# Value projections of two blocks moved from the prologue into attention block 0

## Chip, cores and metric

One core of a Trainium2 chip runs the whole kernel. The metric is the device time of one execution in microseconds; the time before is the median of three runs.

## What is computed

One transformer layer with adaptive layer norm, on x of 2 batches x 1024 tokens x 256 features. Six modulation rows come from a condition. Attention has 16 query heads and 8 key and value heads of 16 features; the feed-forward part has ternary weights, quantised in groups of 64.

```
mod = (silu(c) @ wmod).reshape(2, 6, 1, -1)       # sa, ca, ga, sb, cb, gb
h = layernorm(x) * (1 + ca) + sa
q, k, v = h @ wq.T, h @ wk.T, h @ wv.T
x = x + ga * (softmax(q k^T / 4) v) @ wo.T
h = layernorm(x) * (1 + cb) + sb
gate, up = split(h @ ternary(w_gate_up).T)
x = x + gb * rms_norm(silu(gate) * up) @ ternary(w_proj).T
```

## The kernel before

The 2048 tokens are four blocks of 512 queries (`BQ`); blocks 0 and 1 are batch 0, blocks 2 and 3 are batch 1. The order of every engine is written out by hand; engines meet in semaphores, and a wait holds everything behind it on its engine.

**The prologue** projects the four blocks one after the other. For block i TensorE (PE) makes q in two groups, turns the normalised x of block i + 1 (`turn_x`), makes k, sums the squares of q per head (L851), and makes the values in four tiles (L857) with the sums of the squares of k (`norms_of_k`, L812) between the second tile and the third. ScalarE (ACT) modulates the turned x of the next block into h (L676), stores the high part of each group (L691) and its square (L694), and copies the values out of their bank into `v_all` (L698). h lies in two buffers that alternate, `h_t` and `attn_t`. VectorE (DVE) takes the low part of each group (`split_low`, L1329), the largest norms (L1323) and, in block 3, sums of magnitudes of the first two thirds of the feed-forward weights (L1350). At the end DVE makes a flag from all norms (`make_flag`): it says whether a path with wider operands is needed, which with these inputs is not taken. PE turns the widths in for it (L877), turns wo (L872), and each of PE, DVE and SyncE reads the flag and branches. ACT copies the turned wo (L704). Three products without use (`REST_FLAG`, L880) stand ahead of PE's branch.

**Attention block 0** follows (`turn(0, False, ...)`), 32 units: four quads of heads by eight tiles of 128 keys. A unit has two score products in pairs (L913), two exponentials over 1024 columns (L715), which are numbered 2u and 2u + 1 in unit u, and four weighings of the values with them (L926), two units later (`LAG`). In block 0 the scores go round three banks, so PE can be three exponentials ahead. The eight units of a quad gather in one bank; DVE takes it (`take_quad`, units 9, 17 and 25) before PE may begin the next.

Beside that, block 0 prepares the feed-forward weights. DVE quantises three matrices of 128x2048 in five operations each, at the units in `AT_QUANTISE`: 0 takes magnitudes, 1 compares with the cut and takes the signs, 2 multiplies, 3 joins, 4 forms the result. The bank `misc` is used in turn, each use waiting (`misc_start`) until DVE has read the one before: the gate's rows (`spread_gate`), the turned largest weights (`turn_top`, L996), the bounds (`spread_bounds`), and six lots of turned weights (`turn_weights`, L1015 and L1022, read by L1640 and L1643). From block 1 on, attention runs beside the feed-forward part of the block before. The end works off the last block.

Of the kernel before, what the change touches and what calls it, by code (L numbers as in the profile page):

```python
# [37 lines left out]
P = 128  # L38
HEAD_DIM = 16
HEADS = 16  # L40
# [44 lines left out]
def adaln_layer(nc, x, wq, wk, wv, wo, w_gate_up, w_proj, cond, wmod, out):  # L85
# [26 lines left out]
    with ExitStack() as ctx:  # L112
# [104 lines left out]
        h_bufs = [h_t, attn_t]  # L217
# [63 lines left out]
        v_copied = sem("v_copied")  # L281
        split_made = sem("split_made")
# [70 lines left out]
        FIRST_GATE, FIRST_TOP, FIRST_BOUNDS = 0, 2, 4  # L353
        FIRST_W = (1, 3, 5, 6, 7, 8)
        MISC0 = 3 + W_TURNS
# [29 lines left out]
        REST_WEIGHTS, REST_FLAG, REST_LN2, REST_H2 = 14, 3, 21, 4  # L385
# [9 lines left out]
        NORM_SQUARED = (NORM_FREE / NORM_SLACK) ** 2  # L395

# [255 lines left out]
        def _(act):  # L652
# [17 lines left out]
            def modulate(i):  # L670

                for c in range(KC):
                    act.wait_ge(x_turned, KC * i + c + 1)
                    if i >= 2 and c == 0:
                        act.wait_ge(projected, 4 * (i - 1))
                    nc.scalar.activation(h_bufs[i % 2][:, c, :], xt_ps[:, c, :], ACT.Identity,  # L676
# [5 lines left out]
            for i in range(BLOCKS):  # L682
                e, b = i % 2, i // 2
                for grp in range(3):
# [3 lines left out]
                    act.wait_ge(projected, 4 * i + grp + 1)  # L688
                    if i >= 2 and grp == 0:
                        act.wait_ge(split_stored[e], 16 * STORES * (i // 2))  # L690
                    nc.scalar.activation(splits[e][:, grp, 0, :], src, ACT.Copy)  # L691
# [3 lines left out]
                act.wait_ge(projected, 4 * i + 4)  # L695
# [66 lines left out]
        def _(pe):  # L762
# [56 lines left out]
            for i in range(BLOCKS):  # L819
                for grp in range(3):  # L820
# [12 lines left out]
                    for c in range(KC):  # L833
# [3 lines left out]
                        ins = mm(dst, lhs, h_bufs[i % 2][:, c, :], start=(c == 0), stop=(c == KC - 1))  # L837
# [15 lines left out]
                if i:  # L853
                    pe.wait_ge(v_copied, i)
                for t in range(QT):
                    for c in range(KC):
                        ins = mm(v_ps[:, t * P:(t + 1) * P], h_bufs[i % 2][:, c, t * P:(t + 1) * P], wv_t[:, c, :],  # L857
                                 start=(c == 0), stop=(c == KC - 1))
# [4 lines left out]
                    elif t == 1:  # L863
                        norms_of_k(i)


            pe.wait_ge(h_made, KC * BLOCKS)
# [869 lines left out]
```

## Time and profile before

| | us |
|---|---|
| median of three runs | 411.43 |
| lowest, highest | 411.39, 413.3 |
| the profiled execution | 411.15 |
| its span in the trace | 409.3 |
| prologue, up to the first scores of block 0 | 54.4 |
| block 0, up to the first scores of block 1 | 60.7 |
| blocks 1 to 3 and the end | 194.1 |

Over the span PE is busy 95%, ACT 75%, DVE 71%. Times in the trace are microseconds from the start of the span. A row of the timeline gives start, length, engine, line, operation, output and inputs, and in brackets how long the engine was idle ahead of it and what ended that. Rows of PE often have a length that reaches into the next row, as ends are modelled and products overlap; the distance from one start to the next is the better measure of what an operation costs there. ACT's exponentials overlap in the same way.

### The profile page before, as it was taken

What the parts mean: (1) busy time and instruction counts of PE and PEld (TensorE: products, weight loads), DVE (VectorE), ACT (ScalarE), POOL (GpSimd) and SP (SyncE); (2) the same over time, 40 slices, a digit from 0 to 9 for tenths busy, and PEclk for the clock granted to TensorE, in tenths of its full rate; (3) what the DMA queues carried; (4) which work ended last, traced back from release to release, by engine and by line L of the source; (5) the groups of instructions that cost most, each with busy time, mean ns of one, the idle gap of its engine ahead of it and who ended that gap; (6) DMA issues with size and microseconds to landing.
All of it is one profiled execution on the core that took longest, in us unless ns stands there. A gap on an engine that the chain in (4) does not pass through costs nothing.

```text
span 409.3 us, 7352 instructions
## 1 busy us (share of the span) xinstructions
PE 388.2 (95%) x2752; PEld 170.1 (42%) x2752; DVE 288.9 (71%) x689; ACT 307.6 (75%) x385; POOL 88.2 (22%) x128
## 2 busy tenths in 40 slices
PE   7999979999999999999999999999999999999994
PEld 7665522113232344443323443433324434346463
DVE  4977879995526667668666676676656756768995
ACT  2546489999988978878979788789797887841760
POOL 3044000000000044343100442432004425310330
PEclk9999989999999999999999999999999999999995
DMA  7944963000000202020300000002000000000001
GB/s 245 358 157 148 276 157 121 0 21 21 1 21 0 60 0 60 2 58 2 111 0 21 2 21 2 19 2 71 2 0 2 2 0 2 2 26 2 26 3 54
DMA packets 17799, 21.23 MB, mean 52 GB/s; under 512 B 2016, under 2 KB 15072, under 8 KB 17760
## 3 DMA queue, kind: packets, MB, share of 16 engines
q1 hardware_dynamic: 16480, 18.62, 15.0%
q0 software_dynamic: 480, 1.57, 1.1%
q10 hardware_dynamic: 800, 0.53, 0.4%
q8 instruction: 24, 0.39, 0.4%
q14 instruction: 15, 0.12, 0.1%
HBM read 13.90 MB, written 6.82 MB: 51 GB/s over the span
## 4 chain that ended last, share of the span: by engine, by line
PE 74%; ACT 11%; DVE 8%; issue 4%; DMA 2%; SPq 0%; DVEq 0%; ACTq 0%
PE pv L926 23%; PE scores L913 12%; PE ffn L966 12%; ACT probs L715 10%; PE ffn L980 6%; PE scores L837 4%; PE scores L1119 2%; PE ffn L857 2%; PE pv L837 2%; DMA w_gu_t<-in_L_attn_wv_dram 2%; PE misc L943 1%; PE ffn L943 1%; PE ffn L1131 1%; PE misc L1131 1%; PE pv L1076 1%
## 5 line engine op out<-in xcount | busy, mean ns | idle before, releaser
L715 ACT ACTIVATE probs<-scores 128x1024 f32<-128x1024 f32 x235 | 229.6, 1040 | 34.6 <-PE scores L913 34.1
L926 PE MATMUL pv<-probs,v_all 128*32 128x512 f32 x1024 | 137.5, 609 | 1.1 <-DVE pv_squares L1508 0.5
L913 PE MATMUL scores<-q_wide_op,k_wide_op 48*128 48x512 f16 x470 | 81.9, 386 | 6.3 <-ACT probs L715 4.0
L913 PEld LDWEIGHTS scores<-q_wide_op,k_wide_op 48*128 48x128 f16 x470 | 19.7, 93 | 92.9 <-ACT probs L715 63.6
L1549 DVE SCALAR_TENSOR_TENSOR w_neg<-w_pos,ffn 128x256 f32<-128x256 f32 x48 | 20.2, 421 | 45.8 <-ACT w_pos L719 45.5
L966 PE MATMUL ffn<-w_stage,w_gu_t 128*128 128x256 f16 x384 | 50.2, 274 | 1.4 <-DVE w_stage L1271 0.8
L966 PEld LDWEIGHTS ffn<-w_stage,w_gu_t 128*128 128x128 bf16 x384 | 33.7, 97 | 38.0 <-issue 33.0
L624 POOL TENSOR_TENSOR w_neg<-w_pos 128x256 f32<-128x256 f32 x42 | 27.4, 653 | 85.1 <-DVE w_pos L1552 85.1
L621 POOL TENSOR_TENSOR w_neg<-w_pos 128x256 f32<-128x256 f32 x6 | 4.0, 668 | 160.1 <-DVE w_pos L1552 107.5
L926 PEld LDWEIGHTS pv<-probs,v_all 128*32 128x32 f32 x1024 | 20.3, 108 | 40.1 <-issue 34.4
L1271 DVE TENSOR_TENSOR w_neg<-w_pos,w_neg 128x256 f16<-128x256 f32 x48 | 34.4, 716 | 1.6
L625 POOL TENSOR_TENSOR w_neg<-w_neg 128x256 f32<-128x256 f32 x42 | 33.1, 787 | 3.3
L980 PE MATMUL ffn<-w_pr_t,w_neg 128*128 128x256 bf16 x192 | 29.0, 274 | 0.0
L719 ACT ACTIVATE w_pos<-ffn,tanh_scale 128x256 f32<-128x256 f32 x48 | 22.9, 476 | 7.6 <-PE ffn L966 7.6
L1552 DVE SCALAR_TENSOR_TENSOR w_pos<-w_neg,hid_scale,ffn 128x256 f32<-128x256 f32 x48 | 23.1, 481 | 1.7
L715 ACT ACTIVATE probs<-ffn 128x1024 f32<-128x1024 f32 x21 | 23.3, 1111 | 0.6 <-PE ffn L913 0.6
L980 PEld LDWEIGHTS ffn<-w_pr_t,w_neg 128*128 128x128 f16 x192 | 16.9, 98 | 6.2 <-issue 2.0
L1508 DVE STREAM_TRANSPOSE pv_squares<-pv 128x512 f32<-128x512 f32 x16 | 11.4, 711 | 10.9 <-PE pv L926 10.7
L1119 PE MATMUL scores<-w_stage,w_gu_t 128*128 128x512 f16 x64 | 15.2, 380 | 1.0 <-DVE probs L1687 1.0
L1270 DVE CAST w_neg<-w_pos 128x256 f16<-128x256 f32 x48 | 14.1, 294 | 1.7
L768 PE MATMUL pv<-ident 128*128 128x128 f32 x78 | 11.6, 319 | 1.6 <-POOL ident L564 1.6
L768 PEld LDWEIGHTS pv<-ident 128*128 128x128 f32 x78 | 11.4, 234 | 1.6 <-POOL ident L564 1.6
(227 smaller groups left out, 436.6 us busy)
## 6 DMA issues: line engine op xcount, KB each, us to landing
q_wide_op<-q_scratch SPq DMA_DIRECT2D x32, 96.0 KB, 2.3
k_wide_op<-k_scratch SPq DMA_DIRECT2D x16, 192.0 KB, 3.6
x_sb<-_attn_hidden_states_dram SPq DMA_DIRECT2D x4, 512.0 KB, 8.6
w_stage<-in_L_ffn_w_gate_up_dram SPq DMA_DIRECT2D x2, 1024.0 KB, 14.0
q_scratch<-probs SPq DMA_DIRECT2D x8, 256.0 KB, 2.7
out_dram<-w_stage POOLq DMA_DIRECT2D x6, 256.0 KB, 2.7
w_bf<-in_L_wmod_dram SPq DMA_DIRECT2D x1, 1024.0 KB, 9.2
q_scratch<-probs SPq DMA_DIRECT2D x8, 128.0 KB, 3.2
```

The source lines that it names most:

```text
L624: steps.then(nc.gpsimd.tensor_tensor(hid_sq, hid[:, s % 2, :], hid[:, s % 2, :], ALU.mult))
L625: nc.gpsimd.tensor_tensor(sq_sum[:, half, :], sq_sum[:, half, :], hid_sq, ALU.add).then_inc(hid_squared, 1)
L715: nc.scalar.activation(probs[:, u % RING, p], scores_bank(i, u, p)[:], ACT.Exp).then_inc(probs_made, 1)
L768: mm(pv_ps[:, 0:P], ident[:], ident[:], start=True, stop=True)
L837: ins = mm(dst, lhs, h_bufs[i % 2][:, c, :], start=(c == 0), stop=(c == KC - 1))
L913: ins = mm(scores_bank(i, u, p)[:, e, :], k_op[rows, 2 * g + p, kt * P:(kt + 1) * P], q_op[rows, i % 2, 2 * g + p, :], start=True, stop=True)
L926: ins = mm(pv_ps[32 * h:32 * h + 32, :], v_all[:, i // 2, g, kt, h // 2, :], probs[:, u % RING, h // 2, h % 2, :], start=(kt == 0), stop=( ...
L966: ins = mm(gu_ps[:, gu, :], w_gu_t[:, c, gu * H + hc * P:gu * H + (hc + 1) * P], h2[:, c, part, half * HALF:(half + 1) * HALF], start=(c = ...
L980: ins = mm(pj_ps[:, t, :], hid_parts[:, s % 2, part, t * P:(t + 1) * P], w_pr_t[:, hc, :], start=(hc == 0 and part == 0 and t == 0), stop= ...
L1119: ins = mm(scores_ps[s % 2][:, gu, :], w_gu_t[:, c, gu * H + s * P:gu * H + (s + 1) * P], h2[:, c, part, :], start=((c, part) == first), s ...
L1271: v.tensor_tensor(parts[1], src, parts[0], ALU.subtract).then_inc(signal, 1)
L1552: v.scalar_tensor_tensor(hid[:, k, :], silu_g, hid_scale[:], gu_ps[:, 1, :], ALU.mult, ALU.mult).then_inc(hid_made, 1)
```

## The change

The values of blocks 1 and 2 (`LATE_VALUES`) are no longer made in the prologue but in block 0, one tile of 128 tokens per unit: block 1's in units 0 to 3, block 2's in units 10, 12, 14 and 16. They go through the `misc` bank, and DVE copies them into `v_all` behind its operations of units 2 and 18; ACT's copies of these two blocks are gone. Block 1's h gets a buffer of its own, since it is read later now. The gate moves from unit 6 to 5, its copy from 12 to 7, the largest weights from 22 to 24, the bounds from 24 to 26, the scales from 26 to 28 and the turned weights to units 23, 25, 27, 29, 30 and 31. PE's weighing of the keys of block 1 in quad 0 waits for the first copy.

```diff
-        h_bufs = [h_t, attn_t]
+        h_bufs = [h_t, end_x1[:].rearrange("p t d -> p (t d)").rearrange("p (c t) -> p c t", c=KC), h_t, attn_t]
...
-        FIRST_GATE, FIRST_TOP, FIRST_BOUNDS = 0, 2, 4
-        FIRST_W = (1, 3, 5, 6, 7, 8)
+        FIRST_VALUES, FIRST_GATE, FIRST_TOP, FIRST_BOUNDS = (0, 2), 1, 4, 6
+        FIRST_W = (3, 5, 7, 8, 9, 10)
...
-        AT_GATE, AT_GATE_COPY = 6, 12
-        AT_TOP, AT_BOUNDS, AT_MAKE = 22, 24, 26
-
-        AT_QUANTISE = ((0, 1, 2, 3, 4), (6, 7, 8, 10, 11), (13, 14, 17, 18, 19))
+        AT_GATE, AT_GATE_COPY = 5, 7
+        AT_TOP, AT_BOUNDS, AT_MAKE = 24, 26, 28
+        LATE_VALUES, AT_VALUES, AT_VALUES_COPY = (1, 2), ((0, 1, 2, 3), (10, 12, 14, 16)), (2, 18)
+
+        AT_QUANTISE = ((0, 1, 2, 3, 4), (6, 7, 9, 10, 11), (13, 17, 17, 18, 19))
...
-        AT_W = (21, 23, 25, 27, 29, 31)
+        AT_W = (23, 25, 27, 29, 30, 31)
...
+                    last = i == BLOCKS - 1 and grp == 2
+                    if not last:
+                        nc.scalar.activation(splits[e][:, grp, 0, :], src, ACT.Copy)
...
                     nc.scalar.activation(squares[:, grp, :], src, ACT.Square).then_inc(squares_made, 1)
-                act.wait_ge(projected, 4 * i + 4)
+                    if last:
+                        nc.scalar.activation(splits[e][:, grp, 0, :], src, ACT.Copy).then_inc(last_k_high, 1)
+                if i in LATE_VALUES:
+                    continue
+                act.wait_ge(projected, products_until(i) + 4)
...
-                if i:
-                    pe.wait_ge(v_copied, i)
+                if i == BLOCKS - 1:
+                    norms_of_k(i)
+                if i in LATE_VALUES:
+                    norms_of_k(i)
+                    continue
+                if early.index(i):
+                    pe.wait_ge(v_copied, early.index(i))
...
+            pe.wait_ge(wide_made, 1)
+            turn_in(qn_ps[0:1, 0:HEADS], wide[:], ident[0:HEADS, 0:HEADS]).then_inc(flag_turned, 1)
             pe.wait_ge(h_made, KC * BLOCKS)
...
-            pe.wait_ge(wide_made, 1)
-            turn_in(qn_ps[0:1, 0:HEADS], wide[:], ident[0:HEADS, 0:HEADS]).then_inc(flag_turned, 1)
-            pe.wait_ge(v_copied, BLOCKS)
-            for _ in range(REST_FLAG):
-                mm(v_ps[:, 0:P], ident[:], ident[:], start=True, stop=True)
-            pe.wait_ge(wo_copied, B)
+            def value_tile(n, t):
+
+                if t == 0 and FIRST_VALUES[n]:
+                    misc_start(FIRST_VALUES[n])
+                i = LATE_VALUES[n]
+                for c in range(KC):
+                    ins = mm(misc_ps[:, t * P:(t + 1) * P], h_bufs[i][:, c, t * P:(t + 1) * P], wv_t[:, c, :],
+                             start=(t == 0 and c == 0), stop=(c == KC - 1), skip_group_check=True)
+                if t == QT - 1:
+                    ins.then_inc(misc_made, 1)
...
+                elif u == 1:
+                    pe.wait_ge(wo_copied, B)
...
+                if i == 0 and g == 0 and kt == QT and 1 in LATE_VALUES:
+                    pe.wait_ge(misc_free, FIRST_VALUES[0] + 1)
...
+                    elif any(u in at for at in AT_VALUES):
+                        n = [u in at for at in AT_VALUES].index(True)
+                        value_tile(n, AT_VALUES[n].index(u))
...
-            pe.wait_ge(v_copied, BLOCKS)
+            pe.wait_ge(v_copied, len(early))
...
-                    for r in range(2):
-                        sum_magnitudes(r, FIRST_GROUPS)
+                    sum_magnitudes(0, LAST_GROUPS)
+                    sum_magnitudes(1, FIRST_GROUPS)
...
-                    if i == BLOCKS - 1 and grp < 2:
-                        sum_magnitudes(grp, LAST_GROUPS)
+                    if i == BLOCKS - 2 and grp == 1:
+                        dve.wait_ge(stage_free, 1)
+                        sum_magnitudes(0, FIRST_GROUPS)
+                    if i == BLOCKS - 1 and grp == 0:
+                        sum_magnitudes(1, LAST_GROUPS)
...
+            def copy_values(n):
+
+                dve.wait_ge(misc_made, FIRST_VALUES[n] + 1)
+                i = LATE_VALUES[n]
+                for t in range(QT):
+                    ins = v.tensor_copy(v_all[:, i // 2, :, QT * (i % 2) + t, :, 0:HEAD_DIM],
+                                        misc_ps[:, t * P:(t + 1) * P].rearrange("p (g v c) -> p g v c", g=QUADS, v=2))
+                ins.then_inc(misc_free, 1)
...
+                    if u in AT_VALUES_COPY:
+                        copy_values(AT_VALUES_COPY.index(u))
```

In the order of PE, from block 2's products for k to block 3's first products (`pv` is the bank that k borrows, `ffn` the bank of the values and of the norms of q, `misc` that of the norms of k). Before:

```order
L837 MATMUL pv<-h_t,wk_t 128x512 x2
L851 MATMUL ffn<-probs,q_heads 16x512 x2
L857 MATMUL ffn<-wv_t,h_t 128x128 x4
L812 MATMUL misc<-probs,k_heads 16x512
L857 MATMUL ffn<-wv_t,h_t 128x128 x4
L837 MATMUL scores<-attn_t,wq_t 128x512 x4
```

After:

```order
L851 MATMUL pv<-h_t,wk_t 128x512 x2
L865 MATMUL ffn<-probs,q_heads 16x512 x2
L826 MATMUL misc<-probs,k_heads 16x512
L851 MATMUL scores<-attn_t,wq_t 128x512 x4
L851 MATMUL pv<-attn_t,wk_t 128x512 x2
```

The eight products for the values are gone from both sides of the norms of k. The first units of block 0 on PE, from the first scores on (three banks, named `scores` and `ffn`). Before:

```order
L913 MATMUL scores<-q_wide_op,k_wide_op 128x512 x2
L913 MATMUL ffn<-q_wide_op,k_wide_op 128x512 x2
L913 MATMUL scores<-q_wide_op,k_wide_op 128x512 x4
L913 MATMUL ffn<-q_wide_op,k_wide_op 128x512 x2
L926 MATMUL pv<-probs,v_all 32x512 x4
```

After:

```order
L940 MATMUL scores<-q_wide_op,k_wide_op 128x512 x2
L940 MATMUL ffn<-q_wide_op,k_wide_op 128x512 x2
L903 MATMUL misc<-wv_t,end_x 128x128 x2
L940 MATMUL scores<-q_wide_op,k_wide_op 128x512 x4
L903 MATMUL misc<-wv_t,end_x 128x128 x2
L940 MATMUL ffn<-q_wide_op,k_wide_op 128x512 x2
L955 MATMUL pv<-probs,v_all 32x512 x4
```

A tile of two products now stands behind the scores of each of the first units. DVE around the second quad of block 0 (`pv_squares` is where the quad goes, `w_pos` and `w_neg` are the quantising operations). Before:

```order
L1442 TENSOR_SCALAR w_pos<-w_bf 128x2048
L1444 TENSOR_TENSOR w_pos<-w_pos,w_cut 128x2048
L1445 TENSOR_SCALAR w_neg<-w_bf 128x2048
L1508 STREAM_TRANSPOSE pv_squares<-pv 128x512
L1510 RECIPROCAL inv_den<-pv_squares 128x16
L1511 TENSOR_TENSOR attn<-pv_squares,inv_den 128x16x16
L1514 STREAM_TRANSPOSE attn_t<-attn 128x512
L1447 TENSOR_TENSOR w_pos<-w_pos,w_scale 128x2048
L1449 TENSOR_TENSOR w_neg<-w_neg,w_pos 128x2048
L1451 TENSOR_TENSOR w_neg<-w_neg,w_bf 128x2048
```

After:

```order
L1480 TENSOR_SCALAR w_pos<-w_bf 128x2048
L1555 STREAM_TRANSPOSE pv_squares<-pv 128x512
L1557 RECIPROCAL inv_den<-pv_squares 128x16
L1558 TENSOR_TENSOR attn<-pv_squares,inv_den 128x16x16
L1561 STREAM_TRANSPOSE attn_t<-attn 128x512
L1482 TENSOR_TENSOR w_pos<-w_pos,w_cut 128x2048
L1483 TENSOR_SCALAR w_neg<-w_bf 128x2048
L1485 TENSOR_TENSOR w_pos<-w_pos,w_scale 128x2048
L1487 TENSOR_TENSOR w_neg<-w_neg,w_pos 128x2048
L1498 COPY v_all<-misc 128x4x2x16 x4
L1489 TENSOR_TENSOR w_neg<-w_neg,w_bf 128x2048
```

The quad now stands ahead of the compare and the signs, and four copies of values stand behind the fourth operation.

## Rows read from the trace of the kernel before

**Rows 1.** Stretches: length, busy us (count) of PE, PEld, DVE, ACT, POOL, clock, DMA share, GB/s

```profile
34.10:43.20 9.10, 9.10 (x42) 5.12 (x41) 6.17 (x11) 5.38 (x12) 0.89 (x1) 1.00 0.51 149
...
64.40:74.00 9.60, 9.11 (x74) 2.61 (x72) 9.26 (x12) 9.60 (x12) 0.00 (x0) 1.00 0.08 24
```

**Rows 2.** Timeline (columns as told above), end of block 2's projection, PE and ACT

```profile
40.86 1.16 PE L857 MATMUL ffn<-wv_t,h_t 128*128 128x128 f32 x8
40.93 0.59 ACT L694 ACTIVATE probs<-pv 128x512 bf16<-128x512 f32 x1
...
41.95 0.38 PE L812 MATMUL misc<-probs,k_heads 128*16 128x512 bf16 x1
...
42.26 1.16 PE L857 MATMUL ffn<-wv_t,h_t 128*128 128x128 f32 x8
...
43.26 3.60 PE L837 MATMUL scores<-attn_t,wq_t 128*128 128x512 f32 x8
```

**Rows 3.** Timeline, from DVE's block 2 to the first exponential

```profile
37.25 0.68 DVE L1329 TENSOR_TENSOR probs<-scores,probs 128x512 f16<-128x512 f32 x1
...
43.36 2.32 DVE L1350 TENSOR_REDUCE w_sum<-w_bf 128x16 f32<-128x1024 bf16 x2
...
49.10 0.59 ACT L694 ACTIVATE probs<-pv 128x512 bf16<-128x512 f32 x1
...
50.43 1.16 PE L857 MATMUL ffn<-wv_t,attn_t 128*128 128x128 f32 x8
...
51.63 0.79 ACT L698 ACTIVATE v_all<-ffn 128x128 f32<-128x128 f32 x4 [1.93 <-PE ffn L857]
...
52.18 0.14 DVE L1342 TENSOR_REDUCE wide<-sq_prod 16x1 f32<-16x2 f32 x1
52.27 1.12 ACT L704 ACTIVATE wo_g<-scores 128x512 f32<-128x512 f32 x2
...
52.80 0.14 DVE L1345 TENSOR_SCALAR flag<-flag_f 1x1 int32<-1x1 f32 x1
...
54.43 0.39 PE L913 MATMUL scores<-q_wide_op,k_wide_op 48*128 48x512 f16 x2 [1.00 <-issue]
...
54.94 1.02 ACT L715 ACTIVATE probs<-scores 128x1024 f32<-128x1024 f32 x1 [1.55 <-PE scores L913]
```

**Rows 4.** Timeline, PE at the gate in unit 6, and two exponentials

```profile
66.35 1.16 PE L889 MATMUL misc<-ident,gate_spread 128*128 128x128 f32 x8
...
67.44 0.39 PE L913 MATMUL scores<-q_wide_op,k_wide_op 48*128 48x512 f16 x2
...
67.76 1.07 PE L926 MATMUL pv<-probs,v_all 128*32 128x512 f32 x8
...
71.02 1.95 ACT L715 ACTIVATE probs<-scores 128x1024 f32<-128x1024 f32 x2
```

**Rows 5.** Timeline, second quad, largest and turned weights, exponentials 31 and 64

```profile
82.81 2.29 DVE L1444 TENSOR_TENSOR w_pos<-w_pos,w_cut 128x2048 bf16<-128x2048 bf16 x1
...
83.67 1.21 ACT L715 ACTIVATE probs<-ffn 128x1024 f32<-128x1024 f32 x1
...
86.46 0.72 DVE L1508 STREAM_TRANSPOSE pv_squares<-pv 128x512 f32<-128x512 f32 x1 [0.75 <-PE pv L926]
...
96.81 0.27 PE L996 MATMUL misc<-ident,w_most 128*2 128x128 f32 x1 [0.64 <-DVE w_gu_t L1640]
...
115.17 0.39 PE L913 MATMUL scores<-q_wide_op,k_wide_op 48*128 48x512 f16 x2
...
115.81 1.04 ACT L715 ACTIVATE probs<-scores 128x1024 f32<-128x1024 f32 x1
```

**Rows 6.** Stretches (PE alone, clock, DMA), and the timeline's stopped exponential

```profile
54.40:57.40 3.00, 1.68 (x14) 1.00 0.86 236
57.40:61.40 4.00, 4.00 (x22) 0.57 1.10 224
...
61.80 1.02 ACT L715 ACTIVATE probs<-ffn 128x1024 f32<-128x1024 f32 x1 [0.34 <-PE ffn L913]
```

More of the change, by code:

```diff
@@ L281, in adaln_layer @@
         v_copied = sem("v_copied")
+        last_k_high = sem("last_k_high")
         split_made = sem("split_made")
@@ L384, in adaln_layer @@
         AT_LAST_PJ = 30
-        REST_WEIGHTS, REST_FLAG, REST_LN2, REST_H2 = 14, 3, 21, 4
+        REST_WEIGHTS, REST_LN2, REST_H2 = 14, 21, 4
         MOD_ATTN, MOD_REST = (0, 1), (2, 5, 3, 4)
@@ L395, in adaln_layer, with products_until @@
         NORM_SQUARED = (NORM_FREE / NORM_SLACK) ** 2
+        early = [i for i in range(BLOCKS) if i not in LATE_VALUES]
+        def products_until(i):
+            return 3 * i + sum(n < i for n in early)
         def quad_loads(i):
@@ L674, in modulate @@
                     if i >= 2 and c == 0:
-                        act.wait_ge(projected, 4 * (i - 1))
-                    nc.scalar.activation(h_bufs[i % 2][:, c, :], xt_ps[:, c, :], ACT.Identity,
+                        act.wait_ge(projected, products_until(i - 1))
+                    nc.scalar.activation(h_bufs[i][:, c, :], xt_ps[:, c, :], ACT.Identity,
                                          bias=mod_cols[:, 0, c, i // 2:i // 2 + 1],
@@ L687, in _ @@
                     src = q_ps[:, grp, :] if grp < 2 else k_ps[:]
-                    act.wait_ge(projected, 4 * i + grp + 1)
+                    act.wait_ge(projected, products_until(i) + grp + 1)
                     if i >= 2 and grp == 0:
                         act.wait_ge(split_stored[e], 16 * STORES * (i // 2))
-                    nc.scalar.activation(splits[e][:, grp, 0, :], src, ACT.Copy)
+                    last = i == BLOCKS - 1 and grp == 2
+                    if not last:
+                        nc.scalar.activation(splits[e][:, grp, 0, :], src, ACT.Copy)
                     if i and grp == 0:
@@ L836, in _ @@
                         lhs = wq_t[:, c, grp * P:(grp + 1) * P] if grp < 2 else wk_t[:, c, :]
-                        ins = mm(dst, lhs, h_bufs[i % 2][:, c, :], start=(c == 0), stop=(c == KC - 1))
+                        ins = mm(dst, lhs, h_bufs[i][:, c, :], start=(c == 0), stop=(c == KC - 1))
                         if c == KC - 1:
@@ L862, in _ @@
                         modulation_rest(2 * KC + t)
-                    elif t == 1:
+                    elif t == 1 and i < BLOCKS - 1:
                         norms_of_k(i)
+            pe.wait_ge(wide_made, 1)
+            turn_in(qn_ps[0:1, 0:HEADS], wide[:], ident[0:HEADS, 0:HEADS]).then_inc(flag_turned, 1)
             pe.wait_ge(h_made, KC * BLOCKS)
@@ L1163, in wide_operands @@
             def wide_operands():
+                pe.wait_ge(wo_copied, B)
                 for i in range(BLOCKS):
@@ L1177, in wide_operands @@
                             lhs = wq_t[:, c, grp * P:(grp + 1) * P] if grp < 2 else wk_t[:, c, :]
-                            ins = mm(dst, lhs, h_t[:, c, :], start=(c == 0), stop=(c == KC - 1))
+                            ins = mm(dst, lhs, attn_t[:, c, :], start=(c == 0), stop=(c == KC - 1))
                         ins.then_inc(gen_projected, 1)
@@ L1328, in split_low @@
                 dve.wait_ge(squares_made, 3 * i + grp + 1)
+                if i == BLOCKS - 1 and grp == 2:
+                    dve.wait_ge(last_k_high, 1)
                 v.tensor_tensor(splits[i % 2][:, grp, 1, :], src, splits[i % 2][:, grp, 0, :],
@@ L1621, in turn @@
                             scales(r)
-                        if u in units:
-                            quantise(r, units.index(u))
+                        for op, at in enumerate(units):
+                            if u == at:
+                                quantise(r, op)
+                    if u in AT_VALUES_COPY:
+                        copy_values(AT_VALUES_COPY.index(u))
                     if u == AT_GATE_COPY:
```

8 lines of the change are left out of this document (4 added, 4 removed).

## Prediction, made before the changed kernel was run

> **What bounds the kernel now.** I read the table of stretches first, then the timeline of the projections, then the chain through attention block 0. In the table [rows 1] the reader is to see that TensorE (PE) is busy for 9.10 of 9.10 us in the projection of block 2, while ScalarE (ACT) and VectorE (DVE) are not full: the projections are PE's. In block 0 ACT is the full engine: 9.60 of 9.60 us from 64.40, with PE busy 9.11. An exponential follows the last one after 0.904 us (two from 71.02 take 1.95, of which the second alone is 1.04 [rows 4]): number 0 starts at 54.94, number 31 at 83.67, number 64 (the first of block 1) at 115.81 [rows 3, 5]. 64 steps of 0.904 are 57.86 us and the stretch takes 60.87, so ACT loses only 3.0 us in block 0. PE needs 0.32 us per pair of score products and 1.0 for the weighing (66.35, 67.44, 67.76 in [rows 4]: 0.32 from the scores to what follows). That is 1.64 us per unit, or 1.55 where two score pairs meet, against ACT's 1.81. So work taken out of the projections leaves a full engine, and work put into block 0 meets one that has 0.2 us per unit to spare: that is what the sum has to weigh.
>
> **The prologue.** (a) At the end of block 2's projection PE starts the first half of the values at 40.86, ACT's square of k ends at 40.93 + 0.59 = 41.52, the norms of k run at 41.95, the second half at 42.26 and block 3's first product at 43.26 [rows 2]. Without the values the norms of k can start 0.05 after the square, at 41.57, and the next product 0.31 later (the step from 41.95 to 42.26), at 41.88: 1.38 us earlier, not the 2.2 us that PE spends on the values, because the wait for the square takes part of their place. Block 1 has the same pattern and gives 1.37. Block 3's first product then starts at 43.26 - 2.75 = 40.51.
>
> (b) Next late is DVE. Its split of block 2's first q stays at 37.25, behind the normalised rows; from there I add its steps, start to start in the trace: 0.60 for a split or a reduction of norms, 1.16 for a sum of magnitudes (2.32 for two [rows 3]). The sum that moves into block 2 runs while DVE waits for the square of k, so it costs nothing; without that wait it would cost 1.16. The split of k follows the square at 41.52 - 1.37 = 40.15. Behind it stand two reductions, two sums, a split, a sum, a split, two reductions (the last 0.71) and the flag's steps (1.07 up to 52.32): 0.60 + 1.20 + 2.28 + 0.60 + 1.13 + 0.60 + 1.31 + 1.07 = 8.8, which ends the widths at 48.97 instead of 52.18 + 0.14 = 52.32. PE arrives together: the square of k, at 49.10 + 0.59 before [rows 3], comes 2.75 earlier and 0.5 more because it now runs ahead of the high part, so it ends at 46.45; norms of k at 46.50, values from 46.81 to 48.9. So the flag (0.62 after the widths: 52.32 to 52.80 + 0.14 [rows 3]) is made at 49.6.
>
> (c) PE's first scores came 1.04 us after the last wait ahead of the branch, the copy of wo that ended at 52.27 + 1.12 = 53.39 [rows 3]. That wait moves behind the branch; ahead of it stays ACT's copy of block 3's values, which ends at 46.81 + 1.09 + 1.99 = 49.89 (1.99 is 50.43 to 51.63 + 0.79 [rows 3]). The three idle products go too. First scores at 49.89 + 1.04 = 50.93 instead of 54.43, **3.5 us earlier**. The ends of this term are 49.6 + 1.04, if only the flag holds, and 50.15 + 1.04, if PE first has to finish the turns of wo: 50.6 to 51.2. What moves with it: SP's stores of k and the loads of quads 2 and 3 stand behind the same split and come as much earlier; ACT's copies of wo end near 51.0, before the first exponential at 51.45.
>
> **Block 0 up to the largest weights.** (d) A tile of values is half of the eight gate products, which hold PE for 1.09 us (66.35 to 67.44 [rows 4]): 0.55 us, eight times. In units 0 and 1 PE waits anyway: it is busy 1.68 of 3.00 us from 54.40 [rows 6]. By unit 5, where the gate now stands, I take PE to be 0.5 us behind, so the gate stops ACT for 0.64 us instead of 0.14. The stop of 0.52 at 61.80 [rows 6] comes from the low clock (0.57 from 57.40) and I take it to be gone, since the tiles fill the idle time ahead of it. Number 31 then starts at 51.45 + 28.02 + 0.76 = 80.2 instead of 83.67.
>
> (e) The second quad: DVE took it 2.79 us after number 31 started (86.46 [rows 5]). In units 10 to 17 PE needs 4 x 2.19 + 4 x 1.55 = 14.96 us against ACT's 14.46, so it is up to 0.7 us late there: quad at 80.2 + 2.79 + 0.7 = 83.7. DVE is ready for it at 82.81 - 3.3 (its start moves with the flag) + 0.85 (one copy) + 0.3 (a wait for the first quad) = 80.7 and idles 3 us; that idle time is the cover of the first copy. From the quad to the product that turns the largest weights it was 86.46 to 96.81, 10.35 us, all of it DVE's work, and PE waited 0.64 for it [rows 5]. Two things are added to it: the compare with its sign step, 2.93, which ran ahead of the quad (82.81 [rows 5]), and the copy of block 2's values, 0.85. So the largest weights come at 83.7 + 14.1, **at 97.85**: 1.0 later than before, though the block started 3.5 earlier.
>
> The copy is not in the trace as DVE would do it. Four ACT copies of this shape took 0.79 us together [rows 3]; four operations of DVE on 128x512 would be 4 x 0.68 = 2.7 (the split at 37.25 [rows 3]). I take 0.85, near the row of the same shape, and keep 2.7 for the range. The Trainium skill (VectorE: DVE Perf Modes, the section on the TRN2 errata) states a fixed part per instruction for PSUM sources and advises against small tiles; its 120 cycles plus 128 give 0.26 us each as an estimate, 1.03 for four. By that the sum would be 0.2 us later; its figure for 512 columns, 0.66, agrees with the trace's 0.68, and no run here shows one of 128.
>
> (f) From there on PE is the bound. Before, 115.17 - 96.81 = 18.36 us from the largest weights at unit 22 to block 1's first scores [rows 5]. Now they stand at unit 24: 0.2 for themselves, six units of 1.64 and one of 1.55, five turned weights, taken at 0.55, and the bounds, taken at 0.85, make 15.2, so block 1 starts at 113.05 instead of 115.17. The same count for before (six of 1.64, three of 1.55) gives 18.3, which bears the two estimates out.
>
> **Sum**: -3.5 at the start, +4.5 (46.9 us instead of 42.4 from the first scores to the largest weights), -3.15 to the end of block 0: **-2.1 us**. Behind that nothing changes. The profiled execution took 411.15 us (span 409.3, 1.85 around it); 411.15 - 2.1 = 409.05. The median, 411.43, lies 0.28 higher, so on its scale the forecast is 409.3. A measurement of this kernel can tell about 0.5%, 2.06 us, from no change, and the forecast lies right on that line. The terms that I chose (first scores +-0.3, gate and late PE 1.2 in all, other copies +0.2) put the forecast between 408.7 and 409.9.
>
> **Rivals.** (1) *The clock falls on the tiles.* For: it fell 3 us after the first scores, when PE had been idle for 1.0 us at the branch and then busy 1.68 of 3.00. Against: the tiles fill part of just that. A low stretch (about 3.4 us at half rate) takes 1.7 us from PE; before, only 0.52 reached ACT, now PE has no room, so I take 2.0 over the forecast: 411.3. The Trainium skill (TensorE: Matmul & The Clock Gate, Part 1) has the clock go by recent activity, and lets the moment differ from run to run; the trace shows one such fall at the start, and no run here shows how it varies. (2) *It stays low twice as long*, as at the end of the kernel, where TensorE ran slowly for longer: place the first units, price 4.0, 413.3, slower than before; it decides once the low time passes 3.6 us. (3) *DVE's chain behind the second quad is longer*: copies at 0.68 each add 1.9 to the wait at the largest weights: 411.2. For: nothing covers them there. Against: the row of the same shape. (4) *The prologue gives the two gaps alone*, 2.75, because something else holds the branch: 410.0. (5) *PE is not late*: the tiles fall into its waits wholly, the gate costs 0.14 and the second quad is not late, 1.2 better: 408.1.
>
> **How the numbers follow.** Forecast 0.54, rival 1 0.12, rival 2 0.07, rival 3 0.08, rival 4 0.08, rival 5 0.11. Of the forecast I count 0.32 as over 0.5% faster and 0.22 as within; with rival 5 faster is 0.43. Within: 0.22 + 0.12 + 0.08 + 0.08, and 0.01 of rival 2, 0.51. Slower: 0.06. The range goes from rival 5 to just above rivals 1 and 3, 408.0 to 411.7; it leaves out rival 2 and the far ends.
>
> **What would show it.** In the profile after: first scores at 50.9 (later than 51.7 says rival 4); full clock through the first units, with exponential 7 not stopped; second quad near 83.7 with DVE idle 3 us ahead of it; the four copies at about 0.85; PE waiting for DVE at the largest weights near 97.9; block 1's first scores near 113. It is wrong if PE does not wait there, or if ACT's stops in units 5 to 17 come to much more than 1 us.

## The result, and the profile after

| | before | changed |
|---|---|---|
| median, us | 411.54 (22 runs) | 410.32 (22 runs) |
| lowest, highest | 410.29, 414.61 | 408.68, 411.6 |
| ratio of the changed kernel to the one before | | 0.996 [0.9947, 0.9973] |
| span of the profiled execution | 409.3 | 408.2 |

The changed kernel is 0.4% faster, 1.2 us by the medians and 1.65 by the ratio, which is less than the 0.5% at which I had set "no change"; a second measurement (e9, below) gave 0.9969 [0.9946, 0.9991]. The forecast was 409.3, the range 408.0 to 411.7.

I read the stretches first. The columns are those of [rows 1].

```profile
11.60:15.00 3.40, 3.23 (x9) 1.82 (x8) 3.02 (x18) 1.55 (x2) 0.00 (x0) 0.50 1.08 351
52.60:55.60 3.00, 2.98 (x22) 1.57 (x26) 2.34 (x5) 2.50 (x3) 0.00 (x0) 1.00 0.92 243
55.60:59.60 4.00, 4.00 (x30) 1.50 (x25) 3.96 (x3) 4.00 (x6) 0.00 (x0) 1.00 0.76 194
32.80:41.90 9.10, 7.81 (x26) 3.30 (x24) 8.46 (x11) 5.58 (x10) 3.50 (x2) 1.00 0.38 125
62.50:72.10 9.60, 9.38 (x74) 2.73 (x70) 8.62 (x13) 9.22 (x11) 0.00 (x0) 1.00 0.18 63
```

Two of them answer to [rows 6]: in block 0's first units PE is now busy 2.98 of 3.00 us instead of 1.68, and the clock stays full. The fall is in the first row instead: this execution ran the projections from 11.6 to 15.0 at half the clock (0.50, the lower of TensorE's two levels), and the one before did not. Block 1's first product, which the change does not move in PE's order, starts 1.31 later (before, then changed):

```profile
24.57 0.68 PE L837 MATMUL scores<-attn_t,wq_t 128*128 128x512 f32 x1
...
25.88 1.10 PE L851 MATMUL scores<-end_x,wq_t 128*128 128x512 f32 x2
```

Of that, 1.15 is the fall: e3, e4, e8 and e10 (below) do not have it and start this product at 24.73 to 24.75. Where the other 0.16 comes from is not shown. All that follows is therefore counted from that product.

The fourth row answers to the first of [rows 1]: PE was busy for 9.10 of 9.10 us there and is now for 7.81. The last answers to the second of [rows 1]: ACT no longer fills its stretch (9.22 of 9.60, 9.60 before), PE nearly does (9.38, 9.11 before).

The end of block 2's projection (timeline; it answers to [rows 2]):

```profile
40.38 0.60 PE L865 MATMUL ffn<-probs,q_heads 128*16 128x512 bf16 x2
...
40.98 0.59 ACT L704 ACTIVATE probs<-pv 128x512 bf16<-128x512 f32 x1
...
41.62 0.38 PE L826 MATMUL misc<-probs,k_heads 128*16 128x512 bf16 x1 [0.65 <-ACT probs L704]
...
41.94 0.70 PE L851 MATMUL scores<-attn_t,wq_t 128*128 128x512 f32 x1
```

Between the norms of q and those of k nothing stands any more, and PE waits 0.65 us for the square: that is the part of the values' place that the wait took.

The way to the first scores (timeline; it answers to [rows 3]):

```profile
50.20 0.14 DVE L1377 TENSOR_REDUCE wide<-sq_prod 16x1 f32<-16x2 f32 x1
...
50.40 0.17 PE L887 MATMUL ffn<-ident,wide 16*1 16x16 f32 x1
50.44 0.78 ACT L712 ACTIVATE v_all<-ffn 128x128 f32<-128x128 f32 x4 [1.97 <-PE ffn L876]
...
50.50 1.09 PE L893 MATMUL scores<-ident,attn 128*128 128x128 f32 x8
...
50.80 0.14 DVE L1380 TENSOR_SCALAR flag<-flag_f 1x1 int32<-1x1 f32 x1
...
52.59 0.39 PE L940 MATMUL scores<-q_wide_op,k_wide_op 48*128 48x512 f16 x2 [1.00 <-issue]
...
53.10 1.02 ACT L729 ACTIVATE probs<-scores 128x1024 f32<-128x1024 f32 x1 [0.82 <-PE scores L940]
```

The flag is made at 50.94, PE's last product ends at 51.59, ACT's copies of block 3's values end at 51.22, and the first scores come at 52.59. Which of the three held them the rows do not tell; the experiments do.

A tile of values in block 0, and the places that answer to [rows 5] (timeline):

```profile
79.57 0.39 PE L940 MATMUL scores<-q_wide_op,k_wide_op 48*128 48x512 f16 x2
...
79.89 0.71 PE L903 MATMUL misc<-wv_t,h_t 128*128 128x128 f32 x4
...
80.54 0.39 PE L940 MATMUL scores<-q_wide_op,k_wide_op 48*128 48x512 f16 x2
...
82.28 1.02 ACT L729 ACTIVATE probs<-ffn 128x1024 f32<-128x1024 f32 x1
...
85.87 0.72 DVE L1555 STREAM_TRANSPOSE pv_squares<-pv 128x512 f32<-128x512 f32 x1 [3.27 <-PE pv L955]
...
88.12 2.29 DVE L1482 TENSOR_TENSOR w_pos<-w_pos,w_cut 128x2048 bf16<-128x2048 bf16 x1
...
94.63 0.88 DVE L1498 COPY v_all<-misc 128x128 f32<-128x128 f32 x4
...
99.94 0.27 PE L1025 MATMUL misc<-ident,w_most 128*2 128x128 f32 x1 [1.29 <-DVE w_gu_t L1690]
...
115.12 0.39 PE L940 MATMUL scores<-q_wide_op,k_wide_op 48*128 48x512 f16 x2
```

A tile holds PE from 79.89 to 80.54, 0.65 us. DVE idles 3.27 us ahead of the second quad, and then PE waits 1.29 us for DVE at the largest weights: the same work, on the wrong side of the quad.

This table holds the steps of every kernel that the argument needs, in us from start to start in the traces, from block 1's first product on, so that the clock in the projections plays no part. Number 31 and 64 are exponentials, as in the prediction.

| | first scores | to number 31 | to the second quad | to the largest weights | to number 64 | sum |
|---|---|---|---|---|---|---|
| before | 29.86 | 29.25 | 2.78 | 10.35 | 19.00 | 91.24 |
| changed | 26.71 | 29.70 | 3.59 | 14.07 | 15.68 | 89.73 |
| order alone (e1) | 29.24 | 28.86 | 2.72 | 10.35 | 19.00 | 90.17 |
| values twice (e2) | 29.24 | 29.70 | 3.59 | 14.06 | 15.68 | 92.26 |
| new table without tiles (e6) | 29.24 | 28.76 | 2.82 | 13.31 | 15.67 | 89.81 |
| cut ahead (e4) | 26.71 | 29.70 | 3.59 | 12.70 | 15.68 | 88.37 |
| block 1 alone late (e7) | 27.97 | 29.41 | 3.57 | 12.70 | 15.68 | 89.32 |
| cut ahead, copies behind (e5) | 26.21 | 29.69 | 3.59 | 12.70 | 15.67 | 87.88 |

Up to number 64 the changed kernel gains 1.51 us. From there to number 255, the last, it loses 0.41 (246.43 against 246.02), so 1.10 is left. The span is 1.10 shorter too, but only because two differences cancel: block 1's first product comes 1.31 later (1.15 of it by the fall in the projections), and behind number 255 the time is 1.31 shorter (46.20 against 47.51), where the clock falls in every execution, at a differing moment.

Not all of the 1.51 belongs to the change. 0.45 of it is the fall of [rows 6], which of all the profiled executions only that of the kernel before has (e1, below). At full clock the change gains 1.06 up to number 64 and 0.65 up to number 255. What the falls cost on the average of the runs, which gave 1.2, the traces do not show.

### The profile page after: what moved, and what is told of

It is laid out like the page before. It is cut to its first block, busy times and chain, and to the rows that moved or that the text cites. A ratio compares the mean times of both kernels' runs of the same rounds, so it can differ in the third digit from the quotient of the medians.

```text
span 408.2 us, 7344 instructions
## 1 busy us (share of the span) xinstructions
PE 386.4 (95%) x2746; PEld 168.6 (41%) x2746; DVE 290.5 (71%) x697; ACT 306.8 (75%) x377; POOL 88.2 (22%) x128
## 3 DMA queue, kind: packets, MB, share of 16 engines
q1 hardware_dynamic: 16480, 18.62, 15.2%
## 4 chain that ended last, share of the span: by engine, by line
PE 75%; DVE 12%; ACT 8%; issue 4%; DMA 1%; DVEq 0%; ACTq 0%
PE pv L955 24%; PE scores L940 13%; PE ffn L995 11%; ACT probs L729 7%; PE ffn L1009 6%; PE scores L851 4%; PE scores L1151 2%; PE pv L851 2%; PE misc L972 1%; PE ffn L972 1%; PE misc L903 1%; DMA x_sb<-_attn_hidden_states_dram 1%; PE ffn L876 1%; PE ffn L940 1%; PE scores L819 1%
## 5 line engine op out<-in xcount | busy, mean ns | idle before, releaser
L729 ACT ACTIVATE probs<-ffn 128x1024 f32<-128x1024 f32 x21 | 22.4, 1064 | 0.6 <-PE ffn L940 0.5
L1151 PE MATMUL scores<-w_stage,w_gu_t 128*128 128x512 f16 x64 | 15.2, 380 | 1.0 <-DVE probs L1737 1.0
L1303 DVE CAST w_neg<-w_pos 128x256 f16<-128x256 f32 x48 | 14.1, 294 | 1.7
L701 ACT ACTIVATE probs<-scores 128x512 f16<-128x512 f32 x8 | 4.8, 597 | 12.1 <-PE scores L851 12.1
```

What stands on the lines that cost most here:

```text
L729: nc.scalar.activation(probs[:, u % RING, p], scores_bank(i, u, p)[:], ACT.Exp).then_inc(probs_made, 1)
L1151: ins = mm(scores_ps[s % 2][:, gu, :], w_gu_t[:, c, gu * H + s * P:gu * H + (s + 1) * P], h2[:, c, part, :], start=((c, part) == first), s ...
```

## Where the gain ahead of block 0 comes from: e1 and e2

My theory was that leaving the 16 products of two blocks (32 passes in the timeline) out gives the gain. The rival was that the new order around the flag gives it, and that the values had been hidden. e1 keeps the order and makes all values ahead of block 0 again, with the old table:

```diff
-        FIRST_VALUES, FIRST_GATE, FIRST_TOP, FIRST_BOUNDS = (0, 2), 1, 4, 6
-        FIRST_W = (3, 5, 7, 8, 9, 10)
-        MISC0 = 5 + W_TURNS
+        FIRST_VALUES, FIRST_GATE, FIRST_TOP, FIRST_BOUNDS = (), 0, 2, 4
+        FIRST_W = (1, 3, 5, 6, 7, 8)
+        MISC0 = 3 + W_TURNS
...
+        AT_GATE, AT_GATE_COPY = 6, 12
+        AT_TOP, AT_BOUNDS, AT_MAKE = 22, 24, 26
+        LATE_VALUES, AT_VALUES, AT_VALUES_COPY = (), (), ()
...
+        AT_QUANTISE = ((0, 1, 2, 3, 4), (6, 7, 8, 10, 11), (13, 14, 17, 18, 19))
+        AT_W = (21, 23, 25, 27, 29, 31)
```

> All values are projected ahead of block 0 again and block 0 has the timetable of the kernel before; what stays of the change is the buffer of its own for block 1's operand, the flag's turn and the norms of block 3's keys moved forward, VectorE's long sums moved, and the idle products gone. Measured from block 1's first product to the first scores (29.86 us before, 26.71 after). My theory (the gain comes from leaving 16 products out twice): 29.2 to 29.3, 0.6 less than before, by the three idle products (0.45) and a little of the order; the program 0.6 us shorter than the kernel before, 410.9 against 411.5. Rival (the order around the flag gives the gain, the values were hidden): 26.7 to 27.5, and some 408.7 to 409.2, which would be faster than the changed kernel.

Measured: 29.24 to the first scores, 410.26 us where I expected 410.9 (four of the twelve runs took 413.7 to 413.8, the others 410.0 to 410.3), ratio to the kernel before 0.9994 [0.9963, 1.0025]. The order, with the three idle products gone, gives 0.62 us; the rival's 26.7 to 27.5 falls. Block 0 has before's table and is 0.45 shorter than before's up to the second quad (28.86 + 2.72 against 29.25 + 2.78): in this execution the clock did not fall there, so that is what the fall of [rows 6] cost. e1 has no tiles, and neither has e6, so it is not the tiles that keep the clock full in these units.

e2 makes the values of blocks 1 and 2 in both places:

```diff
-        early = [i for i in range(BLOCKS) if i not in LATE_VALUES]
+        early = list(range(BLOCKS))
...
-                if i in LATE_VALUES:
-                    continue
...
-                if i in LATE_VALUES:
-                    norms_of_k(i)
-                    continue
```

> The changed kernel, but the values of blocks 1 and 2 are also projected and copied ahead of block 0, so the work there is that of the kernel before and block 0 has that of the changed kernel (its copies write the same numbers again). My theory: block 1's first product to the first scores 29.2 to 29.3 (as with the order alone), block 0 from its first exponential to its last 62.5 as in the changed kernel (60.87 before); 2.55 us more than the changed kernel, some 412.9 where it has 410.3, and 1 to 1.4 above the kernel before. Rival (the values were hidden ahead of block 0): 26.7 to 27.5 there, and within 0.8 us of the changed kernel.

Measured: 29.24 and 62.51, as expected to the hundredth, and 412.67 us, ratio 1.0021 [1.0001, 1.0041]. So the values ahead of block 0 cost 29.24 - 26.71 = 2.53 us. The change gains 3.15 ahead of block 0 (0.62 by order, 2.53 by the values), where I had put 3.5.

## What holds the branch: e3 and e5

For the end of that term I had two candidates, the flag and PE's turns of wo. e3 puts more products behind the turns:

```diff
+            pe.wait_ge(v_copied, len(early))
+            for _ in range(4):
+                mm(v_ps[:, 0:P], ident[:], ident[:], start=True, stop=True)
```

> The changed kernel with four products of 128 columns that nobody reads put behind the turns of wo, ahead of the branch; they start at 51.6 at the earliest, 0.45 us long together. Theory A (the branch begins to be taken only when TensorE has ended its last product, and takes 1.00 from there): the first scores move by 0.4 to 0.5, to 27.1 to 27.2 us behind block 1's first product (26.71 in the changed kernel), with 1.0 between the last of the four and the first scores. Theory B (the branch is held by its last wait, for the flag at 50.94, and a product in flight doesn't hold it): no move, 26.7, and 0.5 to 0.6 between the last of the four and the first scores.

Measured (timeline of this kernel):

```profile
50.28 1.06 PE L899 MATMUL ffn<-ident 128*128 128x128 f32 x8
...
51.47 0.39 PE L944 MATMUL scores<-q_wide_op,k_wide_op 48*128 48x512 f16 x2
```

The products took eight passes and 1.06 us, not 0.45, and yet the first scores moved by 0.03 (26.74). Theory A falls: PE's sequencer passes the row of waits from 50.14 on and loads the flag at 50.46, while its products run to 51.34; the idle 1.00 in front of the first scores, the same in both kernels, is a coincidence. Theory B had the move right, but not the cause, as the sequencer of the changed kernel shows (views of single lines; PEldq is PE's sequencer, behind the count the duration in ns, then the first and the last start):

```profile
L1188 PEldq EVENT_SEMAPHORE  x1: 51/51/51, 51.3 to 51.3; - x1
...
L1189 PEldq EVENT_SEMAPHORE  x1: 51/51/51, 51.4 to 51.4; - x1
...
L1236 PEldq EVENT_SEMAPHORE  x1: 51/51/51, 51.5 to 51.5; - x1
...
L1237 PEldq TENSOR_LOAD <-flag x1: 485/485/485, 51.6 to 51.6; - x1
```

L1188 is the wait for ACT's copies of the values, which ended at 51.22; L1236 is the wait for the flag, which had been made at 50.94. The first is passed at 51.26 in the trace, and only then the next ones and the load, 0.11 us apart, though what they wait for is long there. e5 takes that wait from in front of the branch to the first unit's second score product (and has the edit of e4, below, in it):

```diff
-            pe.wait_ge(v_copied, len(early))
             pe.wait_ge(norms_read, 2 * BLOCKS)
...
                 pe.wait_ge(wo_copied, B)
+                pe.wait_ge(v_copied, len(early))
...
                     pe.wait_ge(probs_made, 2 * u + p - 2)
+                elif u == 0 and p == 1:
+                    pe.wait_ge(v_copied, len(early))
```

> The kernel with the cut ahead of the second quad, and in it TensorE's wait for ScalarE's copies of block 3's values moved from ahead of the branch to the first unit's second score product. The run with four more products showed that the branch does not wait for TensorE to end. Theory V (what holds the branch is the end of those copies: the wait is passed 0.04 us behind it, three more waits take 0.11 each and the load of the flag with the branch 1.00): without it the branch goes by the flag, whose wait is passed 0.04 behind VectorE's last step, so the flag's load comes 0.15 behind that step instead of 0.64; the first scores come 26.2 us behind block 1's first product (26.71 in the changed kernel), 0.5 earlier. VectorE's work in block 0 does not start earlier, it was ready 0.35 us ahead of the second quad, so about 0.2 of that is lost at the quad and block 1 comes 0.3 to 0.5 earlier: 0.3 to 0.5 us less than the kernel with the cut alone. Rival F (the flag holds the branch anyway, and the waits behind it are the price): no move of the first scores, 26.7.

Measured: 26.21. Theory V holds, to 0.01. In the rows of this kernel the flag is now what lets go last:

```profile
L1238 PEldq EVENT_SEMAPHORE  x1: 51/51/51, 51.5 to 51.5; - x1
...
L1239 PEldq TENSOR_LOAD <-flag x1: 489/489/489, 51.6 to 51.6; - x1
```

Its timeline has the flag's last step at 51.29 + 0.14 = 51.43 and the first scores at 52.59. I had also expected that 0.2 would be lost again at the second quad; the table shows that nothing is (3.59, sum 0.49 lower). The program took 408.76 us, ratio 0.9931 [0.991, 0.9952]. I had expected 0.3 to 0.5 less than e4, which has 407.85 from another chip; the medians stand the other way round, and the last runs below come back to that.

## What the tiles and the wait cost in block 0: e4, e6, e7

e4 puts one comparison back where DVE waits anyway:

```diff
-        AT_QUANTISE = ((0, 1, 2, 3, 4), (6, 7, 9, 10, 11), (13, 17, 17, 18, 19))
+        AT_QUANTISE = ((0, 1, 2, 3, 4), (6, 7, 9, 10, 11), (13, 14, 17, 18, 19))
```

> The changed kernel with one row of the timetable changed: the third matrix's comparison with its cut (and the sign of it that goes with it) at unit 14 instead of 17, so ahead of the second quad, in the 3.27 us in which VectorE waits for that quad's products. My theory: the quad still starts within 0.1 of where it does (3.59 behind the 31st exponential); from the quad's start to the turn of the largest weights 14.07 becomes 12.0 to 12.8, TensorE's wait of 1.29 us there goes or falls under 0.3, and block 0 takes 61.0 to 61.5 instead of 62.51; the program is 1.0 to 1.5 us shorter than the changed kernel, 408.8 to 409.3. Rival (the two operations take longer than VectorE's idle time, and the quad with all that follows is late by what they take too much): the quad 0.3 or more later, TensorE's wait for the quad's products longer by as much, and no gain or a loss of up to 0.5.

Measured (timeline of this kernel):

```profile
81.48 2.29 DVE L1482 TENSOR_TENSOR w_pos<-w_pos,w_cut 128x2048 bf16<-128x2048 bf16 x1
83.69 0.69 DVE L1483 TENSOR_SCALAR w_neg<-w_bf 128x2048 uint16<-128x2048 uint16 x1
84.72 0.72 DVE L1555 STREAM_TRANSPOSE pv_squares<-pv 128x512 f32<-128x512 f32 x1 [0.35 <-PE pv L955]
...
97.42 0.27 PE L1025 MATMUL misc<-ident,w_most 128*2 128x128 f32 x1
```

The idle 3.27 us of DVE shrink to 0.35, the quad is not later (3.59 behind number 31 in both), PE's 1.29 at the largest weights is gone, and 14.07 becomes 12.70. The program takes 407.85 us, less than the 408.8 to 409.3 that I expected, ratio 0.9916 [0.9888, 0.9943].

e6 has the changed kernel's table, but no tiles and no copies:

```diff
+        FIRST_VALUES, FIRST_GATE, FIRST_TOP, FIRST_BOUNDS = (), 0, 2, 4
+        FIRST_W = (1, 3, 5, 6, 7, 8)
+        MISC0 = 3 + W_TURNS
...
+        LATE_VALUES, AT_VALUES, AT_VALUES_COPY = (), (), ()
```

> All values are projected ahead of block 0, block 0 has the changed kernel's timetable without the eight tiles and the eight copies; it shows what these cost inside block 0, by the difference to the kernel with the values made twice (block 0 62.51 us). Theory P (my prediction's: the tiles make TensorE late for the gate and by 0.7 at the second quad, and the copies behind the quad add 0.88 to VectorE's chain; the rest of the 5.2 us that eight tiles hold TensorE lies in its waits): from the first exponential to number 31 28.4 instead of 29.19, from there to the second quad 2.75 instead of 3.59, from the quad to the largest weights 13.2 instead of 14.06, block 0 60.0 to 60.4, so the tiles and copies cost 2.1 to 2.5. Rival H (the tiles are hidden, the table alone makes block 0 longer): block 0 61.6 or more. Rival T (each tile's 0.64 counts): block 0 below 58.5.

Measured (one run): from the first scores to number 31 28.76 against 29.70 with tiles (e2), 2.82 against 3.59 to the quad, 13.31 against 14.06 to the largest weights; from the first exponential to number 64 60.06 us. Theory P holds. Rival H falls: the new table alone is even 0.36 shorter than the old one (60.42 in e1). Eight tiles at 0.65 hold PE for 5.2 us, and tiles and copies together cost 0.94 + 0.77 + 0.75 = 2.46; the rest of the 5.2 lies in PE's waits.

e7 is e4 with block 1's values alone in block 0:

```diff
+        FIRST_VALUES, FIRST_GATE, FIRST_TOP, FIRST_BOUNDS = (0,), 1, 3, 5
+        FIRST_W = (2, 4, 6, 7, 8, 9)
+        MISC0 = 4 + W_TURNS
...
+        LATE_VALUES, AT_VALUES, AT_VALUES_COPY = (1,), ((0, 1, 2, 3),), (2,)
```

> The kernel with the cut ahead of the second quad, with block 1's values alone made in block 0; block 2's are projected ahead of it as in the kernel before. Compared with the kernel that has the cut ahead (block 1's first product to the first scores 26.71, block 0 61.15). Ahead of block 0 both theories expect 27.9 to 28.0, 1.25 more. Theory D (in block 0's second half VectorE's chain and TensorE's turns are the bound, so four tiles and four copies less there are worth about what they took of it: no lateness of 0.7 at the quad, 0.88 less behind it): block 0 59.4 to 59.9 and the program 0.0 to 0.5 shorter or longer, so the second block's values are worth nothing. Theory S (the tiles of units 10 to 16 lie in waits): block 0 60.6 to 61.1, and the program 0.7 to 1.25 us longer.

Measured: 27.97 to the first scores, and 60.84 from the first exponential to number 64 against 61.15: block 2's tiles cost 0.31 there and save 1.26, so theory S holds in block 0. The sum is 0.95 above e4's. Of the program's difference 0.36 comes back in block 3 (last section), so 0.59 is left, a little below the 0.7 that theory S expected. 409.58 us, ratio 0.9942 [0.9922, 0.9963].

## The clock, and the versions side by side: e8 to e11

e8 is e5 with idle products in a wait for a DMA early in the projections:

```diff
-        REST_WEIGHTS, REST_LN2, REST_H2 = 14, 21, 4
+        REST_WEIGHTS, REST_LN2, REST_H2, REST_VALUES = 14, 21, 4, 4
...
+            keep_warm(REST_VALUES)
             pe.wait_ge(wkv_in, 32)
```

> The kernel with the copies' wait behind the branch, and four products of 128 columns that nobody reads between the turns of wq and those of wk and wv, where TensorE waits 1.0 to 1.15 us for a DMA. The granted clock fell to half at 11.4 to 12.7 us in three profiled executions (the changed kernel's and two of the experiments) and not in three others (the kernel before's among them), and that fall is worth 1.3 us. Theory I (the idle time at 7.6 to 8.9 is what makes it fall): no fall in the projections in the profile, and the times of the runs have no group that lies 1.0 to 1.5 above the lowest one; median 0.5 to 1.0 below the kernel without these products. Theory J (the fall goes by the moment at which the clock rose, which differs from run to run, and not by this idle time): the spread stays as it was, and the median within 0.3.

Measured: 409.21 us, ratio 0.9934 [0.991, 0.9958]. The profiled execution shows no fall in the projections, but the six runs stand in two groups, 407.05 and 407.20, and 409.19 to 409.53. Theory I wanted one group, theory J a median within 0.3 (it is 0.45 above e5's): neither is borne out, and what makes the clock fall is left open. The last three runs put the changed kernel and two versions on one chip.

> The changed kernel once more, on one chip with the two versions that follow, as their base. From its own runs: median 410.0 to 410.5, ratio to the kernel before 0.995 to 0.998. In the profile block 1's first product to the first scores 26.7, block 0 62.5; the clock falls in the projections only if it rose earlier than 6.4 us (in the ten profiled executions so far it fell in the six in which it rose at 4.5 to 6.4 and in none of the four in which it rose at 6.5 to 6.9).

> The version with the comparison with the cut ahead of the second quad. By the traces 1.36 us shorter than the changed kernel: median 408.6 to 409.1 where that one has 410.0 to 410.5, ratio to the kernel before 0.991 to 0.9945. Against that would speak a median within 0.7 of the changed kernel's.

> The version with the cut ahead and the copies' wait behind the branch. By the traces 0.50 us shorter than the one before it and 1.86 shorter than the changed kernel: ratio to the kernel before 0.990 to 0.993. The moment of the clock's fall moves single runs by 1.3 to 2 us, more than this step, so the medians of two versions can stand in the wrong order; the profile settles the step: 26.2 to the first scores, block 0 61.15.

| | median, us | ratio to the kernel before |
|---|---|---|
| changed kernel (e9) | 410.35 | 0.9969 [0.9946, 0.9991] |
| cut ahead (e10) | 408.51 | 0.9909 [0.988, 0.9938] |
| cut ahead, copies behind (e11) | 408.19 | 0.9922 [0.9895, 0.9949] |

The cut ahead of the quad beats the changed kernel, with intervals that do not meet. Between the two versions the runs cannot tell; the traces put the second 0.49 ahead up to number 64 (87.88 against 88.37, in e11 as in e5). The rule of e9 on the clock missed: here it rose at 7.33 and fell at 10.75, in e11 at 7.80 and 11.21.

## Why the prediction was right and where it was wrong

- **(a), the two gaps.** Borne out. Counted from block 1's first product, block 3's first product came 2.63 us earlier (18.68 to 16.05) where I had 2.75; the norms of k start 0.05 behind the square and the next product 0.32 behind that, as I had them.
- **(b), DVE's chain.** Borne out: the widths end at 50.34, less the 1.31 by which block 1's first product is later 49.03 (48.97 predicted, though its terms add up to 48.94), the flag at 49.63 (49.6), ACT's copies of the values at 49.91 (49.89).
- **(c), the first scores: mis-sized by 0.35.** I named the right wait, the copy of the values, but took from it the 1.04 that had stood behind the copy of wo. In the kernel before, the trace has the other waits passed at 52.48 to 52.98 and the flag's load at 53.43, right behind the copy of wo at 53.39 (views of single lines):

```profile
L1203 PEldq EVENT_SEMAPHORE  x1: 51/51/51, 53.0 to 53.0; - x1
...
L1204 PEldq TENSOR_LOAD <-flag x1: 485/485/485, 53.4 to 53.4; - x1
```

Now two waits and the load stand behind the late wait, at 0.11 each, and make it 1.37: 51.28 on the scale of the prediction instead of 50.93. Neither end of the term was it: not the flag alone, and not the turns of wo.
- **(d), the way to number 31: mis-sized by 0.42.** 29.27 forecast, 29.70 measured. Without tiles, but with the gate in its new place (e6), the same way takes 28.76, so the tiles cost 0.94 where I had added 0.5. Against a step of 0.904, exponentials 9, 12 and 13 come late by 0.84 in all (in e6 only 13, by 0.21); for these the prediction had 0.76. Numbers 27 and 31 come late by another 0.27. In e7, without block 2's tiles, they do not: this part of the tiles' cost I had put at nothing. A tile also takes 0.65 us, not 0.55, half of the eight gate products. The stop at 61.80 is gone as I said, but my reason, that the tiles fill the idle time, is not borne out: it is gone in e1 and e6 too, which have no tiles.
- **(e), the second quad and the largest weights.** Borne out: 3.59 for 3.49, DVE idle for 3.27 ahead of it, the four copies 0.88 for 0.85, 14.07 for 14.1. That the quad fits is partly luck: the 0.7 in it was put above what its own sum gives (14.96 - 14.46 = 0.50), and tiles and copies cost 0.77 there (e6). The copies start 0.20 apart and last 0.28 to 0.29 each, so they overlap. The Trainium skill's figures (VectorE: DVE Perf Modes, the section on the TRN2 errata) gave 0.26 each as an estimate and 1.03 for the four, which is higher than the 0.88 measured.
- **(f), to block 1.** 15.2 forecast, 99.94 to 115.12 measured, 15.18.
- **"Behind that nothing changes": missed by 0.41**, nearly all of it in one place of block 3 (below).
- **The sum.** -2.1 forecast, +0.35 from (c), +0.42 from (d), +0.41 behind, and about -0.2 in small steps make -1.1, as the traces have it up to number 255 (-1.10). The forecast of 409.3 was 1.0 too low, and what was on the line at 0.5% fell inside. Of the 2.1, 0.52 was the stop at 61.80: it belongs to the clock of one execution, and no run shows that the change removes it.
- **Rivals.** 1 and 2 did not occur (full clock in the stretches from 52.60); the clock fell in the projections instead, which no rival had. 3 did not: the copies are near the row of their own shape. 4 did not in full: the prologue gave 3.15, between its 2.75 and my 3.5. 5 did not: PE was late at the quad by what I had put.

## What to carry to other kernels

A row of waits in front of a branch costs by its order: put the wait that is released last at the end, or behind the branch, since here each wait after it took 0.11 us even when what it waits for was there. Before adding work to one side of an engine's idle time, see on which side its own long operations stand: one entry of the table was worth 1.36 us here, nearly as much as the whole change up to block 1. And count a program from its first unchanged instruction behind a disturbance, not from the span's start.

## What I had not expected

**PE's sequencer runs ahead of its products.** In e3 the first of the waits ahead of the branch was passed at 50.14, before the first of the extra products began at 50.28, and the flag's load began at 50.46, while these ran to 51.34.

**The clock's fall in the projections.** In eight of the thirteen profiled executions it fell to half there, at 10.7 to 13.2 us, for 3.4 us in most and 6.8 in one, and in five it did not, with the same work in front (but for e8). In the seven of 3.4 us it put block 1's first product off by 1.1 to 1.6 us against the kernels without it, and by 2.6 in the one of 6.8 us; in block 0 of the kernel before it cost 0.45. The five are those in which it rose at 6.54 to 6.94; the eight rose at 4.55 to 6.39 or at 7.33 to 7.80. That is an order seen in the traces, not a cause shown.

**One step of block 3.** In the changed kernel DVE's first step on a hidden tile starts 0.44 us behind ACT's tanh, which ends at 335.99:

```profile
335.50 0.49 ACT L733 ACTIVATE w_pos<-ffn,tanh_scale 128x256 f32<-128x256 f32 x1
...
336.43 0.42 DVE L1596 SCALAR_TENSOR_TENSOR w_neg<-w_pos,ffn 128x256 f32<-128x256 f32 x1 [2.62 <-ACT w_pos L733]
```

and in e7, with half the tiles and copies, 0.09 behind it:

```profile
335.57 0.49 ACT L733 ACTIVATE w_pos<-ffn,tanh_scale 128x256 f32<-128x256 f32 x1
...
336.15 0.42 DVE L1596 SCALAR_TENSOR_TENSOR w_neg<-w_pos,ffn 128x256 f32<-128x256 f32 x1 [2.26 <-ACT w_pos L733]
```

The last block is 0.36 us longer by that in every kernel with eight copies in block 0 (81.76 or 81.77 us from number 192 to 255), and not in the three with four or none (81.41) or the kernel before (81.40). No wait for another engine holds DVE there: its wait for the tanh is passed at 336.03 in the changed kernel and at 336.11 in e7, 0.04 behind the tanh in both, and the step's other wait is for a step of DVE that ended at 333.81. What goes with the delay is the place in DVE's row of instructions: with eight copies the step is the 717th in DVE's trace and starts 0.40 behind the wait in all nine executions; in the other four it is the 706th, 707th or 712th and starts 0.04 behind. The trace also has loads of instructions by DMA near it, at 334.05 and 337.12, but whether they hold the step is not shown, and no run tried it.
